# Next lot's first norm, split and three heads of q and k moved into this lot; weights in six chunks

### What does this kernel compute?

```python
x1 = _ln(x) * (1.0 + scale1) + shift1
qkv = (x1 @ qkv_w + qkv_b).reshape(Bc, Tc, 3, H, DH)
q, k, v = (qkv[:, :, 0], qkv[:, :, 1], qkv[:, :, 2])
attn = jax.nn.softmax(jnp.einsum('bthd,bshd->bhts', q, k) * scale, axis=-1)
attn_out = jnp.einsum('bhts,bshd->bthd', attn, v).reshape(Bc, Tc, INNER)
x = x + gate1 * (attn_out @ out_w + out_b)
x2 = _ln(x) * (1.0 + scale2) + shift2
h = jax.nn.gelu(x2 @ ffn_w1 + ffn_b1, approximate=False)
return x + gate2 * (h @ ffn_w2 + ffn_b2)
```

### Which lines change?

The next lot's norm is cut into three parts: its tokens and its norm are made in quarter 1, its modulation in quarter 2, the split into high and low in quarter 3. Three of the four heads of its q and k are then projected in the tail, one behind the output projection, one behind layer 2's last attention and one behind the second norm's transposes. In the quarters, layer 2's attention comes between the two halves of the output projection, and in the lot's head the values and scores come ahead of layer 2's norm and projection. The weight ring has six chunks of 1 MB in the order of their use instead of two quarters, and a chunk is ordered once the chunk in its place has been used.

```diff
+AHEAD = 3
...
+    fills = qk(0, range(AHEAD, QUAD)) + [("v", g, "act") for g in range(G)]
     for q in range(QUADS):
-        fills += [("s", q, "dve")]
+        fills += [("s", q, "dve")] + (xin if q == 1 else m1 if q == 2 else [])
...
+    fills += nqk[0] + [("y", 0, "dve"), ("y", 1, "dve")] + nqk[1] + [("m2", 0, "dve"), ("m2", 1, "dve")] + nqk[2]
+
+    return fills + [("h", m, "act") for m in range(2 * HALF)]
...
+CHUNK = C
+CHUNKS = 6
+
+
+def chunk_table():
+
+    order = [(0, "q", 0), (0, "k", 0)]
+    for s in range(LOTS):
+        order += [(s, "v", 0)]
+        for q in range(1, QUADS):
+            order += [(s, n, q) for n in ("q", "k", "v")]
+        order += [(s, "f1", 0), (s, "f2", 0)]
+        if s + 1 < LOTS:
+            order += [(s + 1, "q", 0), (s + 1, "k", 0)]
+        order += [(s, "f1", 1), (s, "f2", 1)]
+    return order
+
+
+CHUNK_ORDER = chunk_table()
+CHUNK_AT = {c: n for n, c in enumerate(CHUNK_ORDER)}
...
-        w_ring = sb("w_ring", [P, 2, UNIT, 2, PIECE], F32R)
+        w_ring = sb("w_ring", [P, CHUNKS, CHUNK, 2, PIECE], F32R)
...
+            def chunk_done(n):
+                s, name, i = CHUNK_ORDER[n]
+                if name in ("q", "k"):
+                    ring1.wait_filled(sp, s, "k", QUAD * i + QUAD - 1)
+                elif name == "v":
+                    ring1.wait_filled(sp, s, "v", G * i + G - 1)
+                elif name == "f1":
+                    ring1.wait_filled(sp, s, "h", HALF * i + HALF - 1)
+                elif i == 0:
+                    sp.wait_ge(f2_used.sem, f2_used.at(s, HALF))
+                else:
+                    sp.wait_ge(y_ready.sem, y_ready.at(s, 2))
+
+            def next_chunk(*key):
+                n = CHUNK_AT[key]
+                if n >= CHUNKS:
+                    chunk_done(n - CHUNKS)
+                    chunk(n)
...
+            def lot_units(s):
+
+                last = s + 1 == LOTS
+                if s > 0:
+                    for key in (("k", 1), ("v", 1), ("q", 2), ("k", 2)):
+                        next_chunk(s, *key)
+                else:
+                    next_chunk(s, "q", 2)
+                    next_chunk(s, "k", 2)
+                for key in (("v", 2), ("q", 3), ("k", 3), ("v", 3)):
+                    next_chunk(s, *key)
                 sp.wait_ge(oT_used.sem, oT_used.at(s, 1))
                 unit_out(1)
-                unit(3)
+                next_chunk(s, "f1", 0)
+                next_chunk(s, "f2", 0)
+                if not last:
+                    next_chunk(s + 1, "q", 0)
                 sp.wait_ge(oT_used.sem, oT_used.at(s, 2))
                 unit_out(2)
-                unit_half(0)
+                if not last:
+                    next_chunk(s + 1, "k", 0)
+                next_chunk(s, "f1", 1)
+                next_chunk(s, "f2", 1)
                 sp.wait_ge(oT_used.sem, oT_used.at(s, 3))
                 unit_out(3)
-                ring1.wait_filled(sp, s, "o", H - 1)
-                unit_half(1)
                 if not last:
                     sp.wait_ge(y_ready.sem, y_ready.at(s, 1))
                     unit_out(0)
...
+                    next_chunk(s + 1, "v", 0)
+                    next_chunk(s + 1, "q", 1)
...
+            def q_and_k_next(s, h):
+
+                if s + 1 < LOTS:
+                    pe.wait_ge(mod_ready.sem, mod_ready.at(s + 1, C))
+                    q_and_k(s + 1, 0, (h,))
...
+            def lot(s, r):
 
                 second = r is not None
-                pe.wait_ge(mod_ready.sem, mod_ready.at(s, C))
-                q_and_k(s, 0, range(1))
+                q_and_k(s, 0, range(AHEAD, QUAD))
                 if second:
                     to_tokens(ring2, r, "f", yT, yT_ready, r, C)
-                q_and_k(s, 0, range(1, QUAD))
+                values(s, 0)
+                scores(s, 0)
                 if second:
                     to_features(ring2, r, "m3", xn3, xn3_ready, r, 0)
-                values(s, 0)
+                q_and_k(s, 1, range(1))
                 if second:
                     pe.wait_ge(mod3_ready.sem, mod3_ready.at(r, C))
                     project2(r)
+                q_and_k(s, 1, range(1, QUAD))
                 for q in range(QUADS):
-                    scores(s, q)
-                    if second and q > 0:
-                        attend2(r, q - 1)
                     if q > 0:
-                        project_out(s, q - 1)
-                    if second and q > 0:
-                        project_out2(r, q - 1)
-                    if q < QUADS - 1:
-                        q_and_k(s, q + 1)
+                        scores(s, q)
+                        project_out(s, q - 1, (0, 1))
+                        if second:
+                            attend2(r, q - 1)
+                        project_out(s, q - 1, (2, 3))
+                        if second:
+                            project_out2(r, q - 1)
+                        if q == 1 and s + 1 < LOTS:
+                            lead_tokens(s + 1)
+                        if q == 2 and s + 1 < LOTS:
+                            lead_features(s + 1)
+                        if q < QUADS - 1:
+                            q_and_k(s, q + 1)
                     if second:
                         turn2(r, q)
                         values2(r, q)
...
                         values(s, q + 1)
 
                 project_out(s, QUADS - 1)
-                if second:
-                    attend2(r, QUADS - 1, range(1))
+                q_and_k_next(s, 0)
                 to_tokens(ring1, s, "y", yT, yT_ready, s, 0)
                 if second:
-                    attend2(r, QUADS - 1, range(1, C))
+                    attend2(r, QUADS - 1)
+                q_and_k_next(s, 1)
+                if second:
                     project_out2(r, QUADS - 1)
-                to_features(ring1, s, "m2", xn, xn_ready, s, G)
-                if second:
-                    leave2(r)
-                mlp(s, ahead)
+                to_features(ring1, s, "m2", xn, xn_ready, s, 0)
+                q_and_k_next(s, 2)
+                mlp(s, r)
...
+            def lot(s, r):
+                second, lead_on = r is not None, s + 1 < LOTS
+                q_and_k(s, 0, range(AHEAD, QUAD))
+                values(s, 0)
                 for q in range(QUADS):
-                    if s is not None:
-                        exps(prob, (ring1.emptied_sem["dve"], ring1.emptied(s, "s", q)), exp_ready, DH1)
-                    if r is not None and q > 0:
+                    if q == 0:
+                        q_and_k(s, 1, range(1))
+                    exps(prob, (ring1.emptied_sem["dve"], ring1.emptied(s, "s", q)), exp_ready, DH1)
+                    if q == 0:
+                        if second:
+                            project2(r)
+                        q_and_k(s, 1, range(1, QUAD))
+                    if q == 1 and lead_on:
+                        stage(s + 1)
+                    if q == 3 and lead_on:
+                        lead_high(s + 1)
+                    if second and q > 0:
                         outputs2(r, q - 1)
-                    if s is not None:
-                        if q < QUADS - 1:
-                            q_and_k(s, q + 1)
-                        else:
-                            outputs(s, q)
-                    if r is not None:
+                    if q == 1 and lead_on:
+                        lead(s + 1)
+                    if 0 < q < QUADS - 1:
+                        q_and_k(s, q + 1)
+                    if second:
                         values2(r, q)
-                    if s is not None and q < QUADS - 1:
-                        outputs(s, q)
-                    if r is not None:
+                    outputs(s, q)
+                    if second:
                         exps(prob2, (ring_of(r).emptied_sem["dve"], ring_of(r).emptied(r, "s", q)), exp2_ready, DH2)
-                    if s is not None and q < QUADS - 1:
+                    if q < QUADS - 1:
                         values(s, q + 1)
-                if r is not None:
+                q_and_k_next(s, 0)
+                if second:
                     outputs2(r, QUADS - 1)
+                q_and_k_next(s, 1)
+                q_and_k_next(s, 2)
+                for m in range(HALF):
+                    hidden(s, m)
...
-            def lead(s, turn=None):
+            def lead_norm(s):
                 ring1.wait_emptied(dve, s - 1, "xin", 1)
-                normalise(s, 0, x0_tok)
-                def rest(c):
-                    if turn is not None:
-                        lower_hidden(turn, HALF + 2 + c)
-
-                for m in (HALF, HALF + 1) if turn is not None else ():
-                    lower_hidden(turn, m)
-                modulate(ring1, s - 1, "m1", xm_sum, s, SCALE1, SHIFT1, xm_ready, rest)
+                normalise(s, x0_of[s % 2], lead_spread_ready, lead_rstd_ready, lead_xn_ready)
+
+            def lead_mod(s):
```

(223 more changed lines are left out.)

204 lines of the change are left out of this document (80 added, 124 removed).

### Where does the old version spend its time?

The page is one execution under the profiler, slowest core; times in us unless marked ns, Lnnn a source line. Parts: engine busy times, 40 slices in busy tenths (PEclk is TensorE's granted clock), DMA queues, the critical chain, the costliest instruction groups (busy, mean ns, idle before and its releaser), DMA issues.

```text
span 1922.9 us, 36646 instructions
## 1 busy us (share of the span) xinstructions
PE 1778.7 (93%) x15111; PEld 1489.7 (77%) x15111; DVE 1195.4 (62%) x2671; ACT 851.7 (44%) x1853; POOL 384.6 (20%) x276
## 2 busy tenths in 40 slices
PE   6999799799999989999998999899999985699998
PEld 6999688678778767777786788678778763599998
DVE  3444333664856675676557566754856665688888
ACT  2355443353354345334443543453354331277776
POOL 0146300040013004001400310040013004034333
PEclk9999899899899989999999999999899997699999
DMA  7148533323233133233222423323233120000000
GB/s 284 50 160 318 199 154 123 127 103 154 88 132 154 70 150 132 111 132 132 109 111 88 195 92 110 127 115 154 88 132 154 67 74 1 1 18 18 18 18 23
DMA packets 37823, 215.71 MB, mean 112 GB/s; under 512 B 3660, under 2 KB 11560, under 8 KB 23336
## 3 DMA queue, kind: packets, MB, share of 16 engines
q1 hardware_dynamic: 37672, 213.58, 29.0%
HBM read 188.01 MB, written 25.56 MB: 111 GB/s over the span
## 4 chain that ended last, share of the span: by engine, by line
PE 65%; DVE 18%; issue 8%; POOL 5%; ACT 1%; DMA 1%; SPq 0%; POOLq 0%; DVEq 0%; ACTq 0%
PE bank L773 22%; PE bank L826 14%; PE bank L810 6%; DVE arena L1488 5%; PE bank L722 4%; PE bank L712 4%; PE bank L893 3%; POOL arena L648 2%; DVE split L1460 2%; PE bank L914 2%; PE bank L763 2%; PE bank L939 1%; PE bank L906 1%; PE bank L930 1%; PE bank L752 1%
## 5 line engine op out<-in xcount | busy, mean ns | idle before, releaser
L773 PE MATMUL bank<-xm_high,w_ring 128*128 128x512 f32 x1024 | 328.6, 396 | 4.0 <-DVE xm_low L1517 4.0
L1126 ACT ACTIVATE arena<-bank,col 128x512 f32<-128x512 f32 x256 | 175.8, 689 | 280.1 <-PE bank L773 280.1
L596 POOL TENSOR_TENSOR rstd<-spread,minus_half 128x4 f32<-128x4 f32 x24 | 24.3, 1013 | 1056.4 <-DVE spread L1423 904.7
L773 PEld LDWEIGHTS bank<-xm_high,w_ring 128*128 128x128 f32 x1024 | 193.3, 189 | 45.1 <-DVE xm_low L1517 4.4
L773 PE MATMUL bank<-xm_low,w_ring 128*128 128x512 f32 x512 | 200.2, 391 | 0.0
L596 POOL TENSOR_TENSOR rstd<-ss,minus_half 128x32 f32<-128x32 f32 x32 | 172.8, 5429 | 109.7 <-DVE ss L1523 109.7
L826 PE MATMUL bank<-split,w_out 128*128 128x512 f32 x768 | 184.2, 395 | 1.4 <-issue 1.4
L1488 DVE STREAM_TRANSPOSE arena<-arena 32x512 f32<-32x512 f32 x256 | 180.0, 703 | 4.8
L826 PEld LDWEIGHTS bank<-split,w_out 128*128 128x128 f32 x768 | 141.7, 188 | 39.2 <-issue 9.9
L773 PE MATMUL bank<-w_ring,xm_high 128*128 128x512 f32 x512 | 161.4, 396 | 0.0
L1126 ACT ACTIVATE arena<-bank 128x512 f32<-128x512 f32 x176 | 104.2, 597 | 125.4 <-PE bank L773 78.1
(11 more groups left out here) (153 smaller groups left out, 3274.5 us busy)
## 6 DMA issues: line engine op xcount, KB each, us to landing
w_ring<-w_parts SPq DMA_DIRECT2D x46, 2048.0 KB, 7.9
w_out<-w_parts SPq DMA_DIRECT2D x32, 1024.0 KB, 4.9
w_ring<-w_parts SPq DMA_DIRECT2D x30, 1024.0 KB, 10.2
w_parts<-split SPq DMA_DIRECT2D x40, 512.0 KB, 3.0
arena<-in_L_cond_qkv_w SPq DMA_DIRECT2D x12, 512.0 KB, 9.3
w_ring<-w_parts SPq DMA_DIRECT2D x12, 512.0 KB, 6.7
arena<-in_x SPq DMA_DIRECT2D x4, 1024.0 KB, 8.3
out_x<-arena SPq DMA_DIRECT2D x32, 128.0 KB, 1.7
```

The source lines that it names most:

```text
L596: pool.tensor_tensor(dst, src, minus_half[:, 0:n], ALU.pow).then_inc(dst_ready.sem, 1)
L773: last = mm(ps[:, :], narrow(c, n), wide(c, w), start=((c, n, w) == (0, 0, 0)), stop=((c, n, w) == last_pass))
L1126: act.activation(dst, ps[:, 0:width], func, **kw).then_inc(ring.emptied_sem["act"], 1)
```

### How fast was the old version?

| | before |
|---|---|
| median of 3 runs | 1921.63 us (1921.15 to 1924.22) |
| the profiled execution's own time | 1924.63 us |
| its span in the profile | 1922.9 us |
| TensorE busy with matmuls | 1778.7 us, 93% |
| TensorE loading weights (overlaps) | 1489.7 us, 77% |
| VectorE busy | 1195.4 us, 62% |
| ScalarE busy | 851.7 us, 44% |
| GpSimd busy | 384.6 us, 20% |
| moved by DMA | 215.71 MB, mean 112 GB/s |
| granted TensorE clock over the span | 0.962 of full speed |

### Faster or slower?

Run time went down by 2.2%.

The kernel after takes 1879.14 us (median of 4 runs, 1878.64 to 1881.62) against 1922.8 us for the kernel before, measured beside it (4 runs, 1921.15 to 1924.22): a ratio of 0.9777, with a 95% interval of 0.9761 to 0.9792. That is 43.7 us less. The span of the profiled execution fell from 1922.9 to 1877.3 us.

A forecast was written before the change was run, and what follows sets the result against it. TensorE sets the pace and loses time in the tail: about 6.5 us regained there plus 2 of attention waits, less 0.5 of new waits, 8 us for each of seven lots, 56 us, giving 1866 us, range 1844 to 1890.

The forecast's parts named there:

- Main cause: Tail of each lot: 36 matmuls of the next lot's q and k, 8.2 us, fill TensorE's gaps and leave the next head.
- the gap and the clock after it: One tail: TensorE idle for 6.6 us, then clock 0.71 for 10 us costing about 2.8 us; some 9.5 us each tail.
- The norm hides in the quarters: Quarters 1 to 3: the moved lead norm, 3.6 us then 1.3 us, hides while TensorE projects for 10.93 us.
- The tail's return: Tail: about 6.5 of 9.5 us come back; emptying the last projected head before the MLP and the Gelu wait stay.
- Layer 2's attention: Half of project_out ahead of it covers most of its waits for VectorE's transposes: about 2 us a lot regained.
- New waits: Where ScalarE is held in project2, new waits take back about 0.5 us a lot.
- The sum: Tail and attention gains less new waits: 8 us for each of seven lots, 56 us.
- The last lot's tail: The last lot has no next one, so its tail keeps its gap.
- The way to the other side: Late chunks or the lead's VectorE work in the quarters hold TensorE 10 us a lot: about 1935 us; slower 0.07.

### Why was the prediction right, and where its sum was too large?

The prediction was 1866 us, faster by 56 us; the kernel became faster by 43.7 us, to 1879.14 us, within the range that was given. The cause of the gain was foreseen, and its size was overstated.

**Main cause, confirmed.** TensorE used to stand idle for 6.6 us in the tail that was read, while gate, residual and second norm ran on VectorE and GpSimd, and its clock stood at half for some 7 us of it. The change puts 36 matmuls of the next lot's q and k, 8.2 us of work, into this tail. With only these matmuls put back into the next lot's head, and all else of the change kept, the kernel took 1936.24 us, 57 us more, and the low clock (0.67 over 10 us) came back. So without the projections in the tail nothing of the gain is left: the early norm, the new order and the chunks by themselves cost 0.76% against the kernel before. With the projections in place a part of the new order does give something, as the output projection below shows; the early norm and the chunks were not tried singly. Over the whole span TensorE's idle time fell from 144.2 to 117.0 us and its busy time, for the same 15111 matmuls, from 1778.7 to 1760.3 us: both parts that the prediction priced, the gap and the clock after it, came back.

**The norm hides in the quarters: right in the main.** The prediction let the moved norm hide behind TensorE's projections there. No wait of TensorE is left in the two quarters that were read. They became 1.10 us longer, and as 0.92 us of idle time left them too, their work grew by 2.0 us, 0.3 more than the 1.74 us of transposes moved there. No wait for weights appears in the lots, so the chunks were early enough.

**The tail's return, 6.5 of 9.5 us: too large by some 0.7 us.** The 9.5 us were the idle time and what the slow clock cost behind it. In the tail that was read idle time fell from 6.6 to 3.6 us, and the clock's 2.8 us came back: 5.8 us. The prediction kept two waits in mind, the MLP's banks (measured 0.98 us, and gone when each bank is taken as it is needed) and the Gelu, which shrank from 1.38 to 0.62 us, as layer 2's last transposes now stand ahead of it. It missed two. VectorE added layer 2's last product inside the second norm, and this product now came behind a projected head on TensorE: 0.84 us. With this wait and the one for the banks removed, the kernel took 1867.45 us, 11.7 us less than the changed kernel. And GpSimd's addition of the doubled tokens now fell on VectorE's subtractions of the MLP: 1.19 us. With the addition held until VectorE was free, the kernel took 1869.32 us, 9.8 us less.

**Layer 2's attention, 2 us a lot: too large.** It waited four times a lot for VectorE's transposes, and all four waits are gone. The longest, 1.7 us, lay in the tail and was already part of the 6.6 us; the prediction said that the two overlap. The three in the quarters are 0.46 us each, 1.4 us together, yet it counted 2. With the output projection whole again behind that attention they came back, and the kernel took 1891.41 us, 12.3 us more; lots without another disturbance became 0.9 us longer, and the whole difference would be 1.75 us a lot.

**New waits, 0.5 us a lot: too small.** The head lost 36 matmuls of 0.228 us, 8.2 us, and became only 7.17 us shorter. Of the 1.03 us that are missing, 0.35 us are TensorE's wait for banks that ScalarE empties late, the one that the prediction named; for the remaining 0.7 us the trace shows no wait, and they stay open.

**The sum.** The prediction had 8 us for each of seven lots, 56 us. By the terms above it is 5.8 + 0.9 - 1.0, 5.7 us, or 6.5 us with the attention at 1.75; the traces show 6.2 us for each of the seven passages from lot to lot, 43.4 us. All three terms were sized too favourably, and no error hid another; 2.3 us that were gained ahead of the first scores stood in no term. The last lot's tail kept its gap, as predicted: from the first scores of its fourth quarter to the end both kernels take 392 us.

**The way to the other side** (late chunks or the lead's work on VectorE hold TensorE for 10 us a lot) did not come about: neither shows as a wait in the lots. The changed order did hold a loss that the prediction did not see, in another place. Without the projections the kernel was 15 us slower than the one before, and its waits lie in the tail: 2.2 us ahead of the transposes for the residual, most of it the wait that layer 2's attention had before, and 2.1 us instead of 0.39 for the second norm's modulation.

### What carries over to other kernels?

A gap on the bounding engine is well filled with work of the next round whose input can be made early; price it as the idle time plus what the clock costs after the gap, and expect waits at the seams of the new order: here 3.6 of some 9.4 us stayed in the tail. Do not price a wait twice when it lies in the gap. After such a change, look at what each small operation of the other engines now runs beside: here a moved addition on GpSimd cost TensorE 1.2 us a lot through VectorE, about as much as the banks taken too early. Reordering that only makes room can be a loss on its own, here 0.76%, so judge it with its filling and measure the filling alone.

### What did the runs show of the hardware?

GpSimd's addition of two tiles in SBUF (2.4 us alone) and VectorE's subtraction of two tiles in SBUF (0.69 us alone) did not share their time: the subtraction that met the addition took 2.34 us, near the sum of the 1.77 us that the addition still ran and its own 0.69 us. The Trainium skill, "SBUF — State Buffer", section "SBUF: two separate sides", states that VectorE and GpSimd share one pair of ports, that the pair is held as an exclusive lock for a whole instruction and not split by bandwidth, and that a VectorE instruction with two inputs in SBUF needs it against a GpSimd instruction that reads SBUF. The traces agree: 2.34 us with the addition beside it, 0.69 us without, and 9.8 us of the kernel's time between the two. In the kernel before the same addition met another operation of VectorE, an addition in the second norm's modulation, which took 2.84 us instead of 0.69.

The granted clock stood at its lower level for most of 1039 to 1046 us in the kernel before; it fell within a gap of 2.55 us without a matmul. In the tail ahead of that one it was at its lower level from about 862 us on, after a gap of 1.68 us, and stayed there for 10.2 us, in which TensorE was mostly busy. In the changed kernel, whose longest gap in the tail that was read is 1.19 us, it stayed at 1.00.
